# An expert MLP's product on VectorE, moved half a stage later inside a sorting network

### Which function is being tuned?

```python
y = silu(h @ sg_w) * (h @ su_w) @ sd_w                  # shared MLP
for i in range(16):
    gate_feature = h * pe[i] @ gate_w + gate_b
    gate_weight, gate_idx = top_k(gate_feature, 96)
    gate_weight = softmax(gate_weight)
    gathered = take_along_axis(h, gate_idx)
    g = gathered * gate_weight
    y = y + silu(g @ eg_w[i]) * (g @ eu_w[i]) @ ed_w[i]
```

### What does the change do?

The product of stage s is no longer issued after both groups of stage s, but between group 0 and group 1 of stage s+1. The same number of instructions runs on every engine.

```diff
@@ -1264,15 +1264,15 @@
                                 nc.vector.copy_predicated(high[:, :, 0:alive],
                                                           spread(flags[:, 0:alive].unsqueeze(1), [P, 2, alive, span]),
                                                           aside).then_inc(swapped, 1)
+                                k, part = hook(s - 1)
+                                if g == 0 and part in (1, 2) and t:
+                                    multiply(t - 1, k, part - 1, [mlp_ps])
                             if t and s == 6:
                                 invert(t - 1)
                             if t >= 2 and s == 2:
                                 tail_scale(t - 2)
                             if t >= 2 and s == 8:
                                 update(t - 2)
-                            k, part = hook(s)
-                            if part in (1, 2) and t:
-                                multiply(t - 1, k, part - 1, [mlp_ps])
                     tail_scale(LAST - 1)
```

### Where does the old version spend its time?

How to read it: one execution, slowest core, us unless ns; L and a number is a source line. 1 busy time by engine, 2 the same in 40 slices (tenths; PEclk the granted TensorE clock), 3 DMA queues, 4 the chain that set the end, 5 groups by cost and what they waited for, 6 DMA issues and landing times. The chain is left out here.

```text
span 2718.2 us, 25151 instructions
## 1 busy us (share of the span) xinstructions
PE 1516.4 (56%) x7802; PEld 1224.5 (45%) x7802; DVE 1994.3 (73%) x2247; ACT 1566.2 (58%) x2749; POOL 934.0 (34%) x793
## 2 busy tenths in 40 slices
PE   4897212045345355255345345345578899659994
PEld 3665101044234234234234234334567677458883
DVE  1674899999999999999999999999851477301111
ACT  1232666776877876876876876877751333123341
POOL 0000345545545544544544544544520000021112
PEclk7755655556566565565565565565655755679997
DMA  8000000011011011011011011011112000156662
GB/s 243 1 0 1 18 0 0 0 27 35 9 27 44 1 27 43 0 35 35 0 35 35 0 35 35 0 35 35 27 44 53 1 0 0 43 196 252 236 253 84
DMA packets 51115, 132.36 MB, mean 49 GB/s; under 512 B 8743, under 2 KB 31117, under 8 KB 46670
## 3 DMA queue, kind: packets, MB, share of 16 engines
q1 hardware_dynamic: 37934, 59.80, 8.0%
q0 software_dynamic: 8192, 68.12, 6.6%
q10 hardware_dynamic: 4896, 3.34, 0.4%
HBM read 115.18 MB, written 16.07 MB: 48 GB/s over the span
## 5 line engine op out<-in xcount | busy, mean ns | idle before, releaser
L917 POOL TENSOR_TENSOR moe_less_by<-moe_pairs 128x512 f32<-128x512 f32 (+11 forms) x648 | 823.6, 1271 | 1148.4 <-DVE moe_pairs L1264 858.8
L1261 DVE COPY_PREDICATED moe_pairs<-moe_swap,moe_pairs 128x1024 f32<-128x1024 int32 (+11 forms) x648 | 833.3, 1286 | 66.0 <-ACT moe_swap L1186 64.9
L1264 DVE COPY_PREDICATED moe_pairs<-moe_swap,moe_held 128x1024 f32<-128x1024 int32 (+13 forms) x648 | 798.2, 1232 | 22.3
L1184 ACT ACTIVATE moe_held<-moe_pairs 128x1024 f32<-128x1024 f32 (+13 forms) x648 | 658.3, 1016 | 238.5 <-DVE moe_pairs L1264 235.7
L1186 ACT ACTIVATE moe_swap<-moe_less_by 128x512 f32<-128x512 f32 (+11 forms) x648 | 385.7, 595 | 153.2 <-POOL moe_less_by L917 150.1
L968 PE MATMUL moe_mlp_ps<-moe_picked_t,moe_expert_w 96*96 96x128 f32 (+1 forms) x1088 | 238.6, 393 | 375.7 <-DVE moe_product L1215 373.8
L968 PEld LDWEIGHTS moe_mlp_ps<-moe_picked_t,moe_expert_w 96*96 96x96 f32 x1088 | 208.2, 255 | 396.4 <-DVE moe_product L1215 392.6
L985 PE MATMUL moe_total_ps<-moe_product,moe_expert_w 96*96 96x128 f32 (+1 forms) x1152 | 226.5, 380 | 98.0 <-DVE moe_product L1215 98.0
L932 PE MATMUL moe_gate_ps<-early_gate_e,normed 97*128 97x384 f32 (+1 forms) x272 | 177.5, 804 | 154.7 <-ACT moe_pairs L1058 152.0
L985 PEld LDWEIGHTS moe_total_ps<-moe_product,moe_expert_w 96*96 96x96 f32 x1152 | 206.8, 248 | 119.4 <-DVE moe_product L1215 119.3
L932 PEld LDWEIGHTS moe_gate_ps<-early_gate_e,normed 97*128 97x128 f32 (+1 forms) x272 | 80.1, 324 | 204.5 <-ACT moe_pairs L1058 161.2
(11 more groups left out here) (230 smaller groups left out, 2058.6 us busy)
## 6 DMA issues: line engine op xcount, KB each, us to landing
ex_w<-in_ex_w POOLq DMA_DIRECT2D x34, 1764.5 KB, 9.9
moe_expert_w<-in_expert_w SPq DMA_DIRECT2D x72, 576.0 KB, 4.3
x_slots<-zeros SPq DMA_DIRECT2D x1, 4992.0 KB, 17.3
y_slots<-zeros SPq DMA_DIRECT2D x1, 4992.0 KB, 32.6
ex_x<-x_slots POOLq DMA_DIRECT2D x34, 96.0 KB, 7.7
y_slots<-ex_y ACTq DMA_DIRECT2D x34, 96.0 KB, 1.7
patches<-in_patches SPq DMA_DIRECT2D x2, 864.0 KB, 8.0
out<-ex_h_rows SPq DMA_DIRECT2D x2, 384.0 KB, 3.1
```

The costliest lines, as they stand in the source:

```text
L917: nc.gpsimd.tensor_tensor(by, high[:, 0], low[:, 0], ALU.subtract).then_inc(compared, 1)
L1184: nc.scalar.activation(dst, low[:, :, 0:alive], ACT.Copy).then_inc(marked, 1)
L1261: nc.vector.copy_predicated(low, spread(flags.unsqueeze(1), [P, 2, blocks, span]), high).then_inc(lowered, 1)
L1264: nc.vector.copy_predicated(high[:, :, 0:alive], spread(flags[:, 0:alive].unsqueeze(1), [P, 2, alive, span]), aside).then_inc(swapped, 1)
```

### How fast was the old version?

| | before |
|---|---|
| median of 3 runs | 2715.6 us (2714.91 to 2721.81) |
| profiled execution | 2719.84 us, span 2718.2 us |
| PE / PE weight load busy | 1516.4 / 1224.5 us |
| DVE busy | 1994.3 us (73%) |
| ACT / POOL busy | 1566.2 / 934.0 us |
| DVE predicated copies L1261 and L1264 | 648 each, mean 1286 and 1232 ns |
| DVE, copies of 1408 elements, L1261 and L1264 | mean 1737 and 1702 ns |
| DVE idle before L1261 | 66.0 us, 64.9 of it until ACT's flags L1186 |
| DVE product L1215, inside the sorts | 142, mean 404 ns, idle before them 4.2 us |

### What happened to the run time?

New time over old: 1.0473, so slower.

| | before | after |
|---|---|---|
| median | 2718.7 us (4 runs, 2714.91 to 2722.76) | 2847.05 us (4 runs, 2845.51 to 2849.5) |
| ratio, 95% interval | | 1.0473 [1.0458, 1.0489] |
| span of the profiled execution | 2718.2 us | 2847.9 us |
| DVE idle before L1261, until ACT's flags | 64.9 us | 191.9 us |
| ACT idle before the silu L1111 (153 of them) | 93.0 us | 301.3 us |

The account below looks back on a forecast made before the run. VectorE, hardly stopping before, would wait on the chain product, up-projection, silu, held copy, flags. About 115 us for seven full tiles, plus some 15, less about 15 for the higher clock, gave 2830 us, range 2785 to 2870.

Parts of the forecast that it names:

- the 0.40 us product stays: On VectorE: nothing is removed; the 0.40 us product only comes half a stage later, with all that hangs on it.
- A wait of 1.3 us in a stage with wide moves: VectorE, wide stage, slot's second half: group 1's moves end at T+3.8, flags at T+5.1, so it waits 1.3 us.
- A wait of 2.8 us in a narrow one: VectorE, narrow stage: done at T+1.8, ScalarE's flags at T+4.6, so it waits 2.8 us where 0.92 was waited.
- The waits behind the nine second halves of a tile: VectorE's waits for flags behind a tile's nine second halves: 14 us less 2 already there, so 12 us.
- The first halves lose some 5 us a tile: First halves, projection behind gate and down-projection: some 5 us more lost in narrow stages; seven full tiles give about 115.
- The half-width sort and the step to the next tile: The half-width sort and the stage in which the next tile begins: together some 15 us added.
- Some 15 us come off where TensorE runs at its higher clock: TensorE's matmuls, where they run at the higher clock: about 15 us taken off the loss.
- The way to the other side: Later product gives ScalarE and GpSimd a lead removing 40.8 us of flag waits, closer matmuls hide: 2690 us; faster 3%.
- the starting value: The time of the kernel before the change that the prediction started from, 2715.6 us.

### Why was the prediction right?

The prediction was 2830 us with a range of 2785 to 2870; measured were 2847.05 us, 4.7% more than before (interval 4.6% to 4.9%). The direction, the mechanism and the main term held; three smaller terms were off and largely cancelled, which is luck.

The cause, as the runs show it: the product frees the only PSUM bank of the up-projection, so a product half a stage later starts the next projection half a stage later; ScalarE's silu waits for it, and the held copy and the flags that VectorE needs next stand behind the silu in ScalarE's program. With the silu issued behind the flags and the products left late, the kernel took 2722.73 us against 2719.48 before (ratio 1.0012), so about 125 of the 128 us go with that order. The 3 us left are a balance: at the stages whose flags had stood behind a silu the waits fell below those of the kernel before (0.6 us a full-width sort against 3.0), and waits at other stages rose (5.5 against 3.4); there the trace shows another instruction of ScalarE, ahead of the flags, waiting for TensorE (2.07, 1.33 and 1.01 us in one tile). What the product's place costs alone is not shown.

Point by point:

- Nothing is removed and the 0.40 us product stays: right. VectorE's busy time went from 1994.3 to 1999.5 us; what grew was its idle time until ScalarE's flags, from 64.9 to 191.9 us.
- A wait of 1.3 us in a stage with wide moves (1.7 us each): measured 1.16. A wait of 2.8 us in a narrow one (moves of 0.7 us), where 0.92 was: measured 2.58. Both were made of the chain's durations, product 0.4, matmuls 2.0, silu 0.4, held copy and flags, less the moves that hide it. With half of the matmuls left out of the second halves' projections, the projection and the wait in the narrow stage both shrank by 0.85 us, and the kernel took 2801.73 us: the chain is the limit there.
- The waits behind the nine second halves of a tile come to 14 us less 2 that were there: measured 14.0 less 1.8 in a full-width sort. This is the term that carries the result, about 85 us.
- The first halves lose some 5 us a tile, so that seven tiles give about 115 (by its own terms 17 times seven, 119): too high by nearly all of the 5. Behind them a full-width sort waits 1.5 us where it waited 1.2. A likely reason is that the new wait behind the second half gives TensorE the time for the gate and down-projection; it fits that with only the second halves' products late, so without most of those waits, the first halves cost 2.9 us a full sort (1.9 more ahead of the moves behind them, 1.0 ahead of their products), 0.99 of it at stage 13, where the full change waits for nothing. So seven full sorts waited 92 us more and took 97.5 us longer by the trace, and not 115.
- The half-width sort and the step to the next tile add some 15: too low. The step cost 1.1 us a tile (about 7 us, within the 97.5), where ScalarE's copy of the down-projection's total waits ahead of group 1's flags. The half-width sort alone waited 35 us more before its moves (6.2 to 41.3); 5.8 us of waits ahead of products went, and it took 28.8 us longer. There a group's two moves take half the time while the MLP beside them is that of a full tile, so even the first halves' projections are waited for. The timeline after, where the shared MLP's second half and the first half of the next slot are taken:

```profile
2026.01 3.73 PE L964 MATMUL moe_mlp_ps<-normed,early_shared_w 96*96 96x128 f32 x16 [5.49 <-DVE moe_product L1215]
...
2029.77 0.38 ACT L1111 ACTIVATE moe_silu<-moe_mlp_ps 96x256 f32<-96x256 f32 x1 [3.97 <-PE moe_mlp_ps L964]
...
2030.66 0.45 DVE L1261 COPY_PREDICATED moe_pairs<-moe_swap,moe_pairs 128x256 f32<-128x256 int32 x1 [2.74 <-ACT moe_swap L1186]
...
2037.41 0.38 ACT L1111 ACTIVATE moe_silu<-moe_mlp_ps 96x256 f32<-96x256 f32 x1 [3.46 <-PE moe_mlp_ps L968]
...
2038.78 0.86 DVE L1261 COPY_PREDICATED moe_pairs<-moe_swap,moe_pairs 128x640 f32<-128x640 int32 x1 [3.08 <-ACT moe_swap L1186]
```

- Some 15 us come off where TensorE runs at its higher clock: missed. After the change the 64 recorded projections of expert pairs that a product releases took 2.00 to 2.02 us each, all of them; before, 9 of 64 had taken 1.11 to 1.38, after pauses of 0.92 to 2.42 us. So the late projections had no share of the higher clock, and nothing came off.
- The way to the other side, a lead for ScalarE and GpSimd that would take away the 40.8 us of flag waits: it did not come with the product alone. With the silu moved behind the flags too, the waits at the stages whose flags had stood behind a silu shrank to 0.6 us a full sort, but others grew, and VectorE's idle time before the move stayed at 66.0 us in all, as before.

The sum was right to 17 us because the terms erred both ways: the full sorts without the step to the next tile were put 25 us too high (115 against 90, which is 97.5 less the 7.5 of that step), the half-width sort with that step 21 us too low (15 against 36, which is 28.8 and 7.5), and the 15 us taken off for the clock did not come off. 3 us more came from the starting value, 2715.6 us against 2718.7.

### What carries over to other kernels?

When an instruction of the busiest engine frees a buffer, ask which engine waits for what is written there next, and what stands behind that wait in its program: the cost of moving the instruction is paid there. A stall of an in-order engine that has time to spare is harmless until the next thing in its queue is what the busiest engine needs; placing the waiting instruction behind that thing removed it here (2847 to 2723 us). Small independent work belongs ahead of a wait, where it is free: with the second halves' products ahead of the move again, each filled about 0.4 us of its gap (10.7 us of waits a full sort instead of 14.0).

### What did the runs show of the hardware?

With the later product all 64 recorded projections that a product releases took 2.00 to 2.02 us, where nine had been faster before. The windows of the trace after, over three up-projections of eight records each, and below them a down-projection and the up-projection right behind it (window, its length, PE busy and records, granted clock, DMA share, GB/s):

```profile
1050.60:1052.60 2.00, 2.00 (x9) 0.50 0.00 0
1069.70:1071.60 1.90, 1.90 (x9) 0.50 0.00 0
1098.30:1099.30 1.00, 1.00 (x10) 1.00 0.00 0
1057.40:1060.90 3.50, 3.50 (x16) 0.50 0.00 0
1060.90:1062.80 1.90, 1.90 (x9) 0.54 0.39 63
```

After pauses of 7.56 and 6.83 us the granted clock was 0.50 (1.2 GHz) and a projection took 2.02 us. In the third window it ran right behind gate, transpose and down-projection, the granted clock was 1.00 (2.4 GHz) and it took 1.04 us. Standing in a train was not enough: in the last window the projection also ran right behind a down-projection, one of 3.73 us at granted clock 0.50, and took 1.90 us. Neither did the pause alone tell: before the change a projection after 0.92 us took 1.11 us at one place (1932.64) and 2.02 at another (1664.41). In the changed kernel the projections released by a product, those that the chain waits for, all paid the price of the lower clock; those behind a down-projection took 1.04 to 1.92 us.
